# Layer 1's experts in split fp32r, and the own tokens' chain in single token tiles

**Trace summary.** How to read it: one execution, slowest core, us unless ns; L and a number is a source line. 1 busy time by engine, 2 the same in 40 slices (tenths; PEclk the granted TensorE clock), 3 DMA queues, 4 the chain that set the end, 5 groups by cost and what they waited for, 6 DMA issues and landing times.

```text
span 425.0 us, 7249 instructions; the slowest of 8 cores (424.2 to 425.0 us)
## 1 busy us (share of the span) xinstructions
PE 375.3 (88%) x2851; PEld 268.3 (63%) x2851; DVE 274.5 (65%) x578; ACT 204.4 (48%) x439; POOL 108.4 (26%) x122
## 2 busy tenths in 40 slices
PE   2799999978899999988999899989899988899993
PEld 1468877645666657975326679968454556467882
DVE  5599997767677744994998599895013248523413
ACT  2576431276766641616951594446878804423300
POOL 3380010046876674020002000434300004001000
PEclk9999999999999999999999999999999999999999
DMA  7680026000000000010002000000600069200000
GB/s 188 209 268 4 0 61 187 1 2 2 2 2 9 2 0 2 2 30 2 0 3 74 0 1 2 20 6 1 145 2 2 2 186 305 80 0 2 0 2 25
DMA packets 17963, 19.43 MB, mean 46 GB/s; under 512 B 6402, under 2 KB 15277, under 8 KB 17930
## 3 DMA queue, kind: packets, MB, share of 16 engines
q1 hardware_dynamic: 16042, 16.34, 13.5%
q10 hardware_dynamic: 1888, 2.63, 2.3%
HBM read 18.71 MB, written 0.26 MB: 45 GB/s over the span
## 4 chain that ended last, share of the span: by engine, by line
PE 39%; DVE 27%; issue 13%; ACT 11%; POOL 6%; DMA 2%; SPq 0%; POOLq 0%; DVEq 0%; ACTq 0%
PE PS L417 22%; PE PS L926 4%; DVE R L1911 4%; ACT R L1579 3%; POOL R L1266 3%; PE PS L636 3%; DVE R L1925 3%; ACT R L1451 3%; DVE st L1644 3%; DMA R<-in_xT_dram 2%; DVE nm L1813 2%; PE PS L620 2%; PE PS L596 2%; POOL XT L1283 1%; DVE XT L1694 1%
## 5 line engine op out<-in xcount | busy, mean ns | idle before, releaser
L1221 POOL TENSOR_TENSOR rstd<-ve,nhalf 128x2 f32<-128x2 f32 (+1 forms) x20 | 15.7, 783 | 177.5 <-DVE ve L1651 169.0
L1451 ACT ACTIVATE R<-PS,nm 128x256 f32<-128x256 f32 x80 | 36.8, 474 | 27.1 <-DVE nm L1813 25.7
L1266 POOL TENSOR_TENSOR R<-R,rs 128x1024 f32<-128x1024 f32 x20 | 37.6, 1892 | 33.5 <-DVE rs L1820 33.5
L417 PE MATMUL PS<-R 128*128 128x256 f32 (+1 forms) x168 | 40.2, 393 | 2.1 <-ACT R L1466 0.7
L417 PEld LDWEIGHTS PS<-R 128*128 128x128 f32 x168 | 31.3, 190 | 9.6 <-issue 1.8
L1813 DVE TENSOR_REDUCE nm<-PS 128x4 f32<-128x1024 f32 x20 | 24.4, 1225 | 16.5 <-PE PS L596 9.2
L1579 ACT ACTIVATE R<-PS 128x1024 f32<-128x1024 f32 x32 | 31.0, 1022 | 8.3 <-PE PS L926 8.3
L1830 DVE COPY R<-PS 128x512 f32<-128x512 f32 x40 | 27.3, 687 | 10.2 <-PE PS L620 10.1
L636 PE MATMUL PS<-R 128*64 128x128 f32 x320 | 26.3, 285 | 3.2 <-DVE R L1830 3.1
L620 PE MATMUL PS<-ident,R 128*128 128x128 f32 x160 | 25.8, 285 | 3.6 <-POOL R L1266 3.6
L427 PE MATMUL PS<-zeros 128*128 128x512 bf16 x111 | 27.2, 380 | 0.0
(11 more groups left out here) (275 smaller groups left out, 817.6 us busy)
## 6 DMA issues: line engine op xcount, KB each, us to landing
R<-in_K_rwkv_dram SPq DMA_DIRECT2D x2, 1024.0 KB, 11.6
R<-in_V_rwkv_dram SPq DMA_DIRECT2D x2, 1024.0 KB, 18.2
R<-in_wqkv_l_dram SPq DMA_DIRECT2D x3, 512.0 KB, 11.9
R<-in_fside_dram SPq DMA_DIRECT2D x2, 616.0 KB, 8.6
X<-in_x_dram SPq DMA_DIRECT2D x4, 256.0 KB, 4.4
R<-in_xT_dram SPq DMA_DIRECT2D x1, 1024.0 KB, 10.2
R<-in_w_fcT_dram SPq DMA_DIRECT2D x1, 1024.0 KB, 7.6
R<-in_w_projT_dram SPq DMA_DIRECT2D x1, 1024.0 KB, 10.7
```

Source lines behind the costliest of these rows:

```text
L417: ins = mm(dst, lhsT, rhs, start=(first and i == 0), stop=(last and i == len(pairs) - 1))
L1266: pool.tensor_tensor(E[:, i % 2, h:h + 4], E[:, i % 2, h:h + 4], rs[:, i % 2, h:h + 4].unsqueeze(2).to_broadcast([P, 4, KEYS]), ALU.mult). ...
L1451: ins = act.activation(E[:, i % 2, x], s[:, e, j], ACT.Exp, bias=nm[:, i % 2, x:x + 1], accum_out=sm[:, i % 2, x:x + 1])
```

**Old kernel.**

| what | us |
|---|---|
| time, median of 3 runs | 427.34 (426.77 to 427.57) |
| the profiled execution: its time / its span on the slowest core | 426.75 / 425.0 |
| spans of the 8 cores | 424.2 to 425.0 |
| TensorE busy, whole span | 375.3 (88%) |
| VectorE busy, whole span | 274.5 (65%) |
| TensorE busy from 345 to 385 | 33.98 of 40 |
| TensorE busy from 385 to 415 | 29.75 of 30 |
| granted TensorE clock, 325 to 415 | 1.00 of full speed |
| granted TensorE clock, 415 to 425 | 0.89 |

**Computes.**

```python
x = _layernorm(x + _L1_attn_ref(x, ...))              # self attention; ends in out @ proj_w.T + proj_b
x = _layernorm(x + _L1_xattn_ref(x, ctx, ctx, bias, w_out))   # 77 context tokens, 16 heads
x = _layernorm(x + _L1_ffn_ref(x, ...))

def _L1_ffn_ref(x, ...):
    xln = _ln(x, ln1_w, ln1_b)
    att_out = sigmoid(xln @ Wr) * (xln @ Wv) @ Wo
    rwkv_state = xln @ Ws
    x = x + att_out
    h = _ln(x, ln2_w, ln2_b)
    ...                                               # confidences, bids, one winner of three experts per token
    hr = square(relu(einsum('nc,ech->enh', h, K_rwkv)))        # 2 experts, 256 -> 1024
    out_rwkv = einsum('enh,ehc->enc', hr, V_rwkv)              # 1024 -> 256
    out_trans = h @ W1 * sigmoid(rwkv_state @ W2) @ W3
    all_out = concatenate([out_rwkv, out_trans[None]], axis=0)
    final = einsum('ne,enc->nc', onehot, all_out) * scale
    return x + final
```

**Modification.**

1. Experts in fp32r. Weights K and V and the turned tokens are split into a high part (a copy as fp32r, by GpSimd for K, by ScalarE for V and the tokens) and a rest (a subtraction by VectorE). The square of the hidden layer is taken twice, by ScalarE as the high part and by VectorE in fp32, and VectorE subtracts the one from the other. TensorE multiplies three fp32r products for each fp32 one before. K is loaded right after the attention bias instead of behind the seven small expert weights, and is split while self attention runs.
2. Single token tiles. Each of the four chains of sum, statistics, power, normalisation, turn and copy is written per tile of 128 tokens, with its own semaphore steps and its own PSUM bank; so are the last reciprocal of self attention, the projections that end each sub-layer, and the store of the output. The addition `XO += XP` on GpSimd now waits until the second tile is normalised. Fewer filler matmuls (`spin`) stand ahead of the turns.
3. Order on TensorE behind the third turn: W2, the gates and W1 stand ahead of the experts, W3 between their first and second products; the second expert's output is last, a tile at a time.

```diff
 # TensorE
+            def turn_tiles(src, ready, spins=0):
+                for j in range(TO):
+                    if g.claim(A):
+                        pe.wait_ge(A.free, g.space(A))
+                    s = g.bank(A)
+                    if j == 0:
+                        spin(spins, s)
+                    pe.wait_ge(xn_ready, ready + j)
+                    for c in range(DC):
+                        ins = pe.transpose(s[:, P * c:P * c + P], src[:, j, P * c:P * c + P], ident[:])
+                    ins.then_inc(A.full, 1)
+                    mark("tile", A)
...
-            turn_own(XO, ready=4 * U + 1, spins=14)
-            pe.wait_ge(A.free, g.total(A))
+            turn_tiles(XO, A_NORM, spins=7)
...
             def cross_scores(t):
+                pe.wait_ge(A.free, g.total(A, marks["tile"][t]))
...
-            s = g.bank(V)
             for j in range(TO):
+                if g.claim(V):
+                    pe.wait_ge(V.free, g.space(V))
                 pe.wait_ge(V.free, g.total(V, marks["ov"][j]))
-                ins = accumulate(s[:, D * j:D * j + D], [(oT1[:, c, P * j:P * j + P], w_out[:, c]) for c in range(DC)])
-            ins.then_inc(V.full, 1)
+                accumulate(g.bank(V)[:, 0:D], [(oT1[:, c, P * j:P * j + P], w_out[:, c]) for c in range(DC)]).then_inc(V.full, 1)
...
+            turn_tiles(XN, C_NORM, spins=2)
+            turned_own = g.job(A)
+            pe.wait_ge(A.free, g.total(A, marks["st"][0]))
+            wide(A, W2, lambda c: ST[:, c])
...
+            wide(V, W1, own)
+            pe.wait_ge(krw_split, 1)
+            pe.wait_ge(xos_split, 1)
             for x in range(2):
                 for i in range(HT // 2):
...
-                        ins = accumulate(s[:, NO * j:NO * j + NO], [(Krw[:, x, c, P * m:P * m + P], own(c)) for c in range(DC)])
+                        ins = accumulate(s[:, NO * j:NO * j + NO], project(
+                            lambda w, c: (krwH, krwL)[w][:, x, c, P * m:P * m + P], lambda w, c: xoS[:, w, c]))
...
+            def expert_out(x, j, dst):
+                return accumulate(dst, [pair for k in range(HT) for pair in split3(
+                    lambda w: (heH, heL)[w][:, x, k, P * j:P * j + P], lambda w: (vrwH, vrwL)[w][:, x, k])])
...
+            pe.wait_ge(sq_ready, NH * HT + HT)
+            for j in range(TO):
+                if g.claim(V):
+                    pe.wait_ge(V.free, g.space(V))
+                expert_out(1, j, g.bank(V)[:, 0:D]).then_inc(V.full, 1)
 # SyncE
-            sp.dma_start(out.rearrange("(t p) d -> p t d", p=P), XO[:]).then_inc(st_out, 16)
+            for t in range(TO):
+                sp.wait_ge(xn_ready, D_NORM + t)
+                sp.dma_start(out[P * t:P * t + P, :], XO[:, t]).then_inc(st_out, 16)
 # GpSimd
+            pool.wait_ge(ld_krw, 32)
+            for x in range(2):
+                pool.tensor_copy(krwH[:, x], Krw[:, x]).then_inc(krw_high, 1)
...
+            pool.wait_ge(xn_ready, C_NORM + 1)
             pool.tensor_tensor(XO[:], XO[:], XP, ALU.add).then_inc(x2_ready, 1)
 # ScalarE
+            act.activation(vrwH[:, 0], Vrw[:, 0], ACT.Copy).then_inc(vrw_high, 1)
+            evac_tiles(18, 20)
+            act.activation(vrwH[:, 1], Vrw[:, 1], ACT.Copy).then_inc(vrw_high, 1)
...
-                    act.activation(He[:, x, 2 * i:2 * i + 2], g.bank(A).rearrange("p (m n) -> p m n", m=2), ACT.Relu).then_inc(A.free, 1)
+                    act.activation(hx[:, k % 4], g.bank(A), ACT.Relu).then_inc(A.free, 1)
+                    act.wait_ge(A.free, g.total(A))
+                    act.activation(heH[:, x, 2 * i:2 * i + 2].rearrange("p m n -> p (m n)"), hx[:, k % 4], ACT.Square).then_inc(sqh_ready, 1)
 # VectorE
+            def tile_sum(t, to, again=False):
+                dve.wait_ge(V.full, g.take(V))
+                tt(to[:, t], g.bank(V)[:, 0:D], XO[:, t], ALU.add).then_inc(V.free, 1)
+                dve.wait_ge(V.free, g.total(V))
+                tile_stats(t, to, again)
+            def tile_norm(dst, src=XO, k=0):
+                for t in range(TO):
+                    unit[0] += 1
+                    dve.wait_ge(rstd_ready, unit[0])
+                    ts(dst[:, t], src[:, t], mv[:, t, 0:1], rstd[:, k + t:k + t + 1], ALU.subtract, ALU.mult).then_inc(xn_ready, 1)
...
+            for x in range(2):
+                dve.wait_ge(vrw_high, x + 1)
+                ins = tt(vrwL[:, x], Vrw[:, x], vrwH[:, x].bitcast(F32), ALU.subtract)
+            ins.then_inc(vrw_split, 1)
...
+                    done(tt(sqx[:, k % 2], hx[:, k % 4], hx[:, k % 4], ALU.mult))
+                    dve.wait_ge(sqh_ready, NH * HT + k + 1)
+                    tt(heL[:, x, 2 * i:2 * i + 2].rearrange("p m n -> p (m n)"), sqx[:, k % 2],
+                       heH[:, x, 2 * i:2 * i + 2].rearrange("p m n -> p (m n)").bitcast(F32), ALU.subtract).then_inc(sq_ready, 1)
```

More of the change, by code:

```diff
@@ L64 @@
 ONCE = 10
+A_NORM = 4 * U + 1
+B_NORM = 4 * U + 3
+B_RESID = 4 * U + 5
+C_NORM = 4 * U + 6
+D_NORM = 4 * U + 8
 class Ring:
@@ L169, in decoder @@
         SQ = overlay("SQ", 0, [NH, 2, HT, NC])
+        krwL = overlay("krwL", 11888, [2, DC, HID])
+        vrwH = overlay("vrwH", 20480, [2, HT, D])
+        vrwL = overlay("vrwL", 24576, [2, HT, D])
+        heH = overlay("heH", 0, [2, HT, NO])
+        heL = overlay("heL", 4096, [2, HT, NO])
+        xoS = overlay("xoS", 28672, [2, DC, NO])
         wkv1P = overlay("wkv1P", 24576, [2, DC, 2 * D])
@@ L248, in decoder @@
         SC = r(2256, TO, H, S2)
-        PTx = r(11888, 2, H, P, parts=S2)
+        PTx = r(20480, 2, H, P, parts=S2)
         oT1 = r(28672, DC, NO)
@@ L254, in decoder @@
         w7 = r(16384, 7, DC, D)
-        Krw = r(20480, 2, DC, HID)
+        Krw = r(11888, 2, DC, HID)
         Vrw = r(24576, 2, HT, D)
@@ L260, in decoder @@
         TT = r(11264, DC, NO)
-        SS2 = r(12288, DC, NO)
-        He = r(0, 2, HT, NO)
+        SS2 = r(33792, DC, NO)
+        hx = r(30720, 4, NC)
+        sqx = r(32768, 2, NC)
+        krwH = XT[:].rearrange("p i c n -> p (i c n)")[:, 0:2 * DC * HID].rearrange("p (x c n) -> p x c n", x=2, c=DC)
         PS = ctx.enter_context(nc.psum_tensor("PS", [P, 8, 512], F32))
@@ L293, in decoder @@
         ld_w7 = sem("ld_w7")
-        ld_exp = sem("ld_exp")
+        ld_krw, ld_vrw = sem("ld_krw"), sem("ld_vrw")
+        krw_high, krw_split = sem("krw_high"), sem("krw_split")
+        vrw_high, vrw_split = sem("vrw_high"), sem("vrw_split")
+        xos_high, xos_split = sem("xos_high"), sem("xos_split")
         st_out = sem("st_out")
@@ L445, in await_turned, with turn_own @@
                 pe.wait_ge(V.free, g.total(V, marks["turn"][-1]))
-            def turn_own(src, ready=0, spins=0):
+            def turn_own(src):
                 if g.claim(A):
@@ L1065, in own @@
                 return XOT[:, c]
-            turn_own(XN, ready=4 * U + 2, spins=15)
+            turn_tiles(XN, B_NORM, spins=4)
             pe.wait_ge(ld_w7, 16 * 7)
-            wide(A, Wr, own, spins=4)
+            wide(A, Wr, own, spins=3)
             mark("sg", A)
@@ L1076, in _ @@
             pe.wait_ge(V.free, g.total(V))
+            for j in range(TO):
+                if g.claim(V):
+                    pe.wait_ge(V.free, g.space(V))
+                accumulate(g.bank(V)[:, 0:D], [(G[:, c, P * j:P * j + P], w7[:, Wo, c]) for c in range(DC)]).then_inc(V.full, 1)
+            accumulate(state[:, NO:2 * NO], [(w7[:, Ws, c, P:2 * P], own(c)) for c in range(DC)]).then_inc(A.full, 1)
+            mark("st", A)
+            turn_tiles(XN, C_NORM, spins=2)
+            turned_own = g.job(A)
+            pe.wait_ge(A.free, g.total(A, marks["st"][0]))
+            wide(A, W2, lambda c: ST[:, c])
+            mark("ss2", A)
             if g.claim(V):
@@ L1079, in _ @@
             s = g.bank(V)
-            for j in range(TO):
-                ins = accumulate(s[:, D * j:D * j + D], [(G[:, c, P * j:P * j + P], w7[:, Wo, c]) for c in range(DC)])
+            pe.wait_ge(A.free, turned_own)
+            for t in range(TO):
+                ins = accumulate(s[:, 8 * t:8 * t + 7], [(xo(c, t), gatew[:, c, 0:7]) for c in range(DC)])
             ins.then_inc(V.full, 1)
[L1083 to L1091, removed]
+            wide(V, W1, own)
+            pe.wait_ge(krw_split, 1)
+            pe.wait_ge(xos_split, 1)
             for x in range(2):
@@ L1096, in _ @@
                     s = g.bank(A)
-                    if (x, i) == (0, 0):
-                        spin(4, s)
-                        pe.wait_ge(A.free, turned_own)
                     for j in range(2):
                         m = 2 * i + j
-                        ins = accumulate(s[:, NO * j:NO * j + NO], [(Krw[:, x, c, P * m:P * m + P], own(c)) for c in range(DC)])
+                        ins = accumulate(s[:, NO * j:NO * j + NO], project(
+                            lambda w, c: (krwH, krwL)[w][:, x, c, P * m:P * m + P], lambda w, c: xoS[:, w, c]))
                     ins.then_inc(A.full, 1)
```

(177 more changed lines are left out.)

22 lines of the change are left out of this document (8 added, 14 removed).

**Predicted.** Behind 345 us, the own tokens' serial chain or TensorE's unbroken expert work was taken to end every step. Terms 5 + 3 + 1.5 - 0.7 + 1.3 = 10 us, discounted to 9, gave 418.5 us, 8 times in 10 between 416 and 422.

**Outcome.** New time over old: 0.9763, so faster.

The changed kernel takes 416.9 us (416.76 and 417.10) against 427.05 us before, a ratio of 0.9763 with a 95% interval of 0.9739 to 0.9788. Two further executions, 425.8 and 452.4 us, in which cores of one die ran at a mean clock of 0.82 to 0.93, are left out of the ratio; they are why the median of all four is 421.46.

The account below looks back on a forecast made before the run.

Parts of the forecast that it names:

- Experts, 5 us: In the experts, 64 products on the path go from 0.43 us to 0.35 as split triples, giving back about 5 us.
- The rival, weights that pace each product at 0.215 us: In the experts, three weight loads make each product 0.64 us, 13.5 us more in all: 436 us; slower by over 0.2%: 0.03.
- First two junctions, 3 us: At each of the first two junctions, single tiles hide roughly one power and half a turn and copy: about 1.5 us.
- Third junction, 2.5 less 1 for W2: At the third junction, hiding plus GpSimd's 1.24 us addition leaving the path gives 2.5 us; W2 behind the turn costs 1.
- V split, 0.7 lost: Ahead of the gate product, the V splits put two VectorE passes of 128x2048: 0.7 us lost.
- Tail, 1.3: At the end, one tile instead of two: one norm of 0.41 us and one sum and statistics fewer, about 1.3 us.
- The discount of 1 us for doubled hand-overs: Over the whole sum, 10 us at most is discounted to 9 for hand-overs that single tiles double.

**Why the forecast held, and where its terms were off.**

The forecast was 418.5 us between 416 and 422: terms of 10 us in all, discounted to 9. The kernel took 416.9 us, 10.1 less. The main terms were right; that the total came so near is in part luck, as a core whose clock fell took back about as much as the forecast had left out. The stretches named below are those of the own tokens' chain: from the product that projects self attention's output to the product with Wr, from there to Wo, from Wo to the first product behind the third turn, and from there to the last normalisation.

**Main cause.** Two gains that add up on an undisturbed core: 5.2 us from the faster products of the experts and 6.2 us from working in single token tiles. Each is shown by a run with only the other. With the experts alone back in plain fp32 the kernel took 422.5 us, and the work behind the third turn 36.26 us instead of 31.05. With the chain alone back to pairs of tiles it took 423.5 us, and the stretches up to the Wr product and between the Wo product and the third turn were those of before, 32.17 and 8.31 us, against 28.63 and 5.39.

**Experts, 5 us: right.** The forecast took the pace of split products from the first layer. Measured 5.21 us, 0.081 us for each of 64 products: a product of three fp32r records starts every 0.36 us (0.34 in the first products), one of two fp32 records every 0.43. The Trainium skill (FP8 and Floating Point Precision, "TensorE Precision Notes") counts four passes through the array for true fp32; if an fp32r product is one pass, three are three quarters of it, and by that rule, as an estimate, a product would have gone from 0.43 to 0.32 us. Measured is 0.34 to 0.36. That nothing would starve them held too, though narrowly: on core 1 from 385 to 395 us VectorE was busy for 9.10 of 10 us while TensorE was busy throughout.

**The rival, weights that pace each product at 0.215 us: did not happen.** A weight load lasts 0.19 us in the records of both kernels, but with fp32r the next one starts 0.12 us after it; the loads overlap.

**First two junctions, 3 us: 3.53.** A junction is one pass of sum, statistics, power, norm, turn and copy between two sub-layers; per tile, one tile's step hides behind the other's. The first gave 2.0 (from the projection to the first cross scores 7.98 us instead of 9.95), the second 1.6.

**Third junction, 2.5 less 1 for W2: right in the net, 1.35 instead of 1.5, wrong in the reason.** Measured 2.91 less 1.56 for the product with W2, which now stands behind the turn. The forecast had GpSimd's addition of 1.24 us as a step of the path that leaves it. No norm waited for the addition; it slowed VectorE's norms beside it: with the addition alone put back beside them a norm took 1.34 us instead of 0.41, and the stretch 0.94 us more. The chain of waits had shown the addition; the 1.67 us of the two norms beside it, against 0.73 us at the second turn, showed the harm.

**V split, 0.7 lost: 0.13.** The two VectorE passes of 2.3 us that make the rest of V lie almost wholly in VectorE's wait for the gate product: on core 1 the second ends at 373.6 us and with all of the split taken out the stretch from the Wr to the Wo product was 4.60 us instead of 4.73.

**Tail, 1.3: 1.18, and 0.77 us more at the store,** which the forecast had left out. From the end of the last norm to the end of the span it is 2.19 us instead of 2.96; with the store of both tiles in one it was 2.96 before and 3.34 with pairs put back. Those are core 1's; on six of the other cores it was 2.55 to 2.71 before, so there the store gave back 0.4 to 0.5 us. No run put the store back alone.

**The discount of 1 us for doubled hand-overs: wrong in its reason.** On an undisturbed core the gain was 10 us and more: the span went from 425.0 to 412.9 us, 12.1 us, so the sum of 10 was too small if anything. What took 2 to 2.5 us of it back, on the slowest core, is a step that the forecast did not have. The change also cut the filler matmuls, and single tiles leave TensorE idle for 0.90, 0.66 and 0.25 us around the second turn. On one core of eight its clock then fell to 1.2 GHz for a little over 3 us and 20 records took 6.15 instead of 4.58 us, and the metric is the slowest core. With more fillers in those waits no core fell, and the kernel took 415.4 us. The rest is the start of the work, which lies 1 us apart between cores 0 and 1 already at their first product with the one-hot matrices, at 60 us of 413; its cause stays open.

**What to carry to other kernels.**

Where a serial chain runs over two tiles, try to split every step of it: what one engine does for the second tile hides behind the first. Here it was worth 6.9 us on core 1 with the experts left in fp32 (6.15 up to the last norm, of which 0.94 is GpSimd's addition moved behind the norms, and 0.79 at the store), at the price of more instructions and of idle gaps on TensorE. Fp32r in three products paid here, where TensorE is the limit and the copies and subtractions found idle time on the other engines. When a chain gets shorter, count TensorE's idle time again: fillers that were fitted to the old waits need not fill the new ones, and one core of eight is enough to give back 1.5 us. Where VectorE is in the chain, look at what GpSimd does beside it; here moving one addition behind the norms was worth 0.94 us.

**What the runs showed of the hardware.**

The clock falls on some cores and not on others under the same instructions: the idle gaps of 0.90, 0.66 and 0.25 us are on all eight cores alike, and only core 0 fell, for a little over 3 us. The Trainium skill (TensorE: Matmul & The Clock Gate, "What's actually happening") describes the clock as set by recent activity of the engine, looked at on a schedule of its own that doesn't start with the kernel; one core in eight fits that, and no run here could shift the schedule to show it. In three kernels with these gaps, profiled once each, the core that fell was the one whose second turn came last of the eight, twice, and the last but one once; what that means was not followed up.

A VectorE normalisation of 128x256 took 0.41 us alone and 1.34 us beside a GpSimd addition of 128x512 that lasted 1.26 us, and the addition was not longer for it (1.28 us alone): in this pair the whole of the harm was VectorE's.
